# Gate and rank computations of two expert layers as separate events, and the last output in two transfers

## The diff under test

The event `gate0` becomes `gate0`, `pick0`, `norm0`; `gate1` becomes `gate1`, `prob1`, `pick1`; `rank` becomes `rank`, `rank_end`. Each carries its share of the former VectorE instructions, which are the same as before, and other events can be ordered between them. As `zz`, `ex`, `sel` and other small tiles are shared by both gates and both groups, the second group's `gate0` parts follow the first group's `norm0`, and the last experts' follow `norm0` and the first group's `rank_end`. The gates' exponentials are stages of ScalarE with a time of their own. The assumed costs, `GROUP_LEAD` and many numbers of `PRESSING` change, and with them the order of all events. The last output of each group leaves as two transfers of 128 KB, the first as soon as two of the four tiles are added.

```diff
--- before.py
+++ after.py
@@ -48,12 +48,12 @@
 USED = [4 * P, E0 * P, 9 * P] + [PIECE] * E1
 
 LAST = {0: 3, 1: 15, 2: 3}
-GROUP_LEAD = 3.8
+GROUP_LEAD = 3.9
 TABLE_LOAD = 1.3
 LOAD = 5.0
 ARRIVES = {"ctx": 4.5, "masks0": 5., "masks1": 5., "bias": 7., ("split", 0): 5.5, "split": 14.0, ("ln_stats", "x0"): 7.0, "bo_add": 10.0, "kbs_zero": 8.5}
 
-PRESSING = {'add0': 254, 'add1': -540, 'b3_add': -131, 'back': 243, 'bias': 172, 'bias_split': -413, 'bo_add': 366, 'ctx': -274, 'down0': 129, 'down1': -341, 'downr': 1630, 'gate0': -306, 'gate1': 767, 'hi1': 268, 'kblocks': 1032, 'kbs_zero': -623, 'ln_center': 4, 'ln_norm': -107, 'ln_plain': 862, 'ln_pow': 667, 'ln_stats': 644, 'lo1': 991, 'masks0': -184, 'masks1': 38, 'max': 160, 'nat': 679, 'negmax': 1540, 'onehot': 522, 'onehot_t': -718, 'out_norm': 873, 'plow': 928, 'plow_pool': -487, 'pv': 539, 'rank': 1369, 'scores': 158, 'sort_high': -349, 'sort_low': 692, 'spill': 356, 'split': 158, 'split_low': -1854, 'spots': -295, 'spread': 1018, 'square': 1246, 'stack': 173, 'turn': 727, 'up0': 128, 'up1': -352, 'v1': 615, 'vctx': 308, 'xsplit': -982}
+PRESSING = {'add0': 163, 'add1': -1064, 'b3_add': -30, 'back': 243, 'bias': 172, 'bias_split': -413, 'bo_add': 366, 'ctx': -274, 'down0': 115, 'down1': -291, 'downr': 1823, 'gate0': -287, 'gate1': 767, 'hi1': 270, 'kblocks': 1028, 'kbs_zero': -636, 'ln_center': 4, 'ln_norm': -91, 'ln_plain': 842, 'ln_pow': 329, 'ln_stats': 686, 'lo1': 991, 'masks0': -184, 'masks1': 38, 'max': 160, 'nat': 679, 'negmax': 1574, 'norm0': -306, 'onehot': 535, 'onehot_t': -718, 'out_norm': 658, 'pick0': -306, 'pick1': 767, 'plow': 928, 'plow_pool': -487, 'prob1': 767, 'pv': 539, 'rank': 1386, 'rank_end': 1002, 'scores': 158, 'sort_high': -349, 'sort_low': 692, 'spill': 356, 'split': 158, 'split_low': -1965, 'spots': -296, 'spread': 963, 'square': 1246, 'stack': 173, 'turn': 727, 'up0': 136, 'up1': -350, 'v1': -9, 'vctx': 316, 'xsplit': -982}
 SHARED = 6
 FILL = 1.6
 HOP = 0.17
@@ -143,7 +143,8 @@
 
     def experts1(g, normed, turned):
         chain([("xsplit", g)], normed)
-        gate = chain([("gate1", g), ("rank", g)], turned)
+        gate = chain([("gate1", g), ("prob1", g), ("pick1", g), ("rank", g), ("rank_end", g)], turned, ("norm0", 1),
+                     *[("rank_end", 0)] * g)
         spots = chain([("onehot", g)], gate, *[("back", 0, CH + TILES - 1)] * g)
         for j in range(3):
             for kind in ("sort_high", "sort_low"):
@@ -184,7 +185,7 @@
         e = attention(0, g, k0, e)
         also(e, ("bo_add", g))
         e = normed("x1", g, e)
-        e = experts0(g, e, chain([("gate0", g), ("spread", g)], e))
+        e = experts0(g, e, chain([("gate0", g), ("pick0", g), ("norm0", g), ("spread", g)], e, *[("norm0", 0)] * g))
         e = normed("x2", g, e)
         also(("ln_plain", "x2", g), ("vctx", 2))
         also(("turn", "x2", g), ("split_low", 2, 2))
@@ -254,14 +255,16 @@
     return {"up1": [("pe", 1.35), ("act", .6), ("dve", .69)],
             "down0": [("pe", 1.)], "add0": [("dve", .7)], "spread": [("dve", .4), ("pe", .4), ("act", .6)], "down1": [("pe", .67)],
             "split_low": [("pool", 1.25)], "plow_pool": [("pool", .95 if e[1:2] == (1,) else 1.22)], 
-            "lo1": [("pool", 1.17)], "xsplit": [("act", .6), ("pool", 1.2)], "rank": [("pe", .5), ("dve", 2.6)],
+            "lo1": [("pool", 1.17)], "xsplit": [("act", .6), ("pool", 1.2)], "rank": [("pe", .5), ("dve", 1.5)],
             "onehot": [("dve", 2.2)], "spill": [("dve", 1.2)], "sort_high": [("pe", .87), ("act", .6)], "sort_low": [("pe", .87), ("dve", .7)],
             "spots": [("pe", .25), ("act", .6)], "onehot_t": [("dve", .42)],
             "downr": [("pe", .72), ("act", .29), ("dve", .3)], "back": [("pe", .52)],
             "turn": [("pe", .95), ("act", 1.2 if e[1:2] in (("x1",), ("x3",)) else .6), ("dve", .69)], "v1": [("pe", .8), ("act", .65), ("dve", .69)], "bias_split": [("dve", 1.6)], "square": [("pe", 1.), ("dve", .69 if e[1:2] != ("v1",) else 1.45)],
             "negmax": [("dve", .6), ("pe", .3), ("act", .4)], "pv": [("pe", .3)], "out_norm": [("dve", .78)],
             "hi1": [("act", .62)], "add1": [("dve", 1.1 if e[2:] == (1,) else .7)], "ln_stats": [("dve", 1.28)],
-            "gate0": [("pe", 1.), ("dve", 4.0)], "gate1": [("pe", .9), ("dve", 3.5)],
+            "gate0": [("pe", .6), ("act", .25), ("dve", 1.4)], "pick0": [("dve", .95)], "norm0": [("dve", 1.4)],
+            "gate1": [("pe", .6), ("dve", .5), ("act", .25)], "prob1": [("dve", .65)], "pick1": [("dve", 1.9)],
+            "rank_end": [("dve", 1.3)],
             "ctx": [("pe", .9), ("act", .4), ("dve", 2.4)], "vctx": [("pe", .7), ("dve", 2.2 if e[1:] == (0,) else 1.8)], "bias": [("dve", .7)],
             "masks0": [("act", 1.)], "b3_add": [("pool", 1.27)], "ln_pow": [("pool", 1.5)], "masks1": [("act", .9)], "kbs_zero": [("pool", 3.6)], "bo_add": [("pool", 1.2)]}[k]
 
@@ -270,7 +273,7 @@
 
     if e[0] in ("kblocks", "max", "negmax", "scores", "plow", "plow_pool", "pv", "out_norm"):
         return e[2] // 2
-    if e[0] in ("gate0", "gate1", "spread", "up0", "up1", "hi1", "lo1", "down0", "down1", "add0", "add1", "bo_add", "b3_add",
+    if e[0] in ("gate0", "pick0", "norm0", "gate1", "prob1", "pick1", "rank_end", "spread", "up0", "up1", "hi1", "lo1", "down0", "down1", "add0", "add1", "bo_add", "b3_add",
                 "xsplit", "rank", "onehot", "sort_high", "sort_low", "spots", "onehot_t", "downr", "back", "spill"):
         return e[1]
     return e[2] if e[0] != "split_low" and len(e) > 2 else 0
@@ -278,7 +281,7 @@
 
 def reader(e):
 
-    return 1 if e[0] in ("max", "scores", "up1", "gate0", "gate1", "rank") else len(parts(e)) - 1
+    return 1 if e[0] in ("max", "scores", "up1", "gate1", "rank") else len(parts(e)) - 1
 
 
 def banks_of(e):
@@ -386,9 +389,6 @@
         engine, held = stages[e][s]
         if engine == "act":
             table = other_table(e) or table
-        if e[0] in ("gate0", "gate1") and engine == "dve":
-            order["act"].append(e)
-            clock["act"] = max(clock["act"], t + 1.0)
         if s == 0:
             first.setdefault(kind_of(e), []).append(e)
         else:
@@ -602,11 +602,11 @@
             [sem(f"{name}{l}") for l in range(2)] for name in ("up_mm", "act_ready", "hid_ready", "down_mm"))
         hi1_ready, lo1_ready, added0 = sem("hi1_ready"), sem("lo1_ready"), sem("added0")
         spread_split, spread_mm, spread_ready = sem("spread_split"), sem("spread_mm"), sem("spread_ready")
-        add_read = sem("add_read")
+        add_read, pair_added = sem("add_read"), sem("pair_added")
         in_slots, in_spill = sem("in_slots"), [sem("in_spill0"), sem("in_spill1")]
         routing_ready = sem("routing_ready")
         x_high, x_ready = sem("x_high"), sem("x_ready")
-        sel_ready, rank_mm, which_ready, pos_ready = sem("sel_ready"), sem("rank_mm"), sem("which_ready"), sem("pos_ready")
+        sel_ready, rank_mm, which_ready, pos_ready, ranked = sem("sel_ready"), sem("rank_mm"), sem("which_ready"), sem("pos_ready"), sem("ranked")
         onehot_ready, sorted_high_mm, sorted_low_mm = sem("onehot_ready"), sem("sorted_high_mm"), sem("sorted_low_mm")
         sorted_high, sorted_low = sem("sorted_high"), sem("sorted_low")
         spots_mm, spots_ready, onehot_t_ready = sem("spots_mm"), sem("spots_ready"), sem("onehot_t_ready")
@@ -722,9 +722,11 @@
                 for a, w in enumerate((wh, wl)):
                     sp.dma_start(spill_w[n % 2][:, a, :], w[:, bass.ds(r + first, PIECE)]).then_inc(in_spill[n % 2], 16)
             for g in range(G):
-                sp.wait_ge(add_read, nth[("add1", g, 1)])
-                sp.dma_start(out.rearrange("(g t p) d -> p g t d", g=G, p=P)[:, g], X[:, g]).then_inc(out_done, 16)
-            sp.wait_ge(out_done, 16 * G)
+                for i in range(2):
+                    sp.wait_ge(*((add_read, nth[("add1", g, 1)]) if i else (pair_added, g + 1)))
+                    tt = slice(2 * i, 2 * i + 2)
+                    sp.dma_start(out.rearrange("(g t p) d -> p g t d", g=G, p=P)[:, g, tt], X[:, g, tt]).then_inc(out_done, 16)
+            sp.wait_ge(out_done, 32 * G)
 
         @block.gpsimd
         def _(pool):
@@ -1077,8 +1079,8 @@
                 elif kind == "rank":
                     g = e[1]
                     pe.wait_ge(routing_ready, 2)
-                    pe.wait_ge(sel_ready, n)
-                    take(bank[e][0], pos_ready, n)
+                    pe.wait_ge(sel_ready, nth[("pick1", g)])
+                    take(bank[e][0], ranked, n)
                     one = onecol[:, 0:1].broadcast_to([P, P])
                     for t in range(T):
                         for t_ in range(t + 1):
@@ -1100,7 +1102,7 @@
                                               start=(t == 0), stop=(t == T - 1))
                     mm.then_inc(sorted_low_mm if low else sorted_high_mm, 1)
                 elif kind == "spots":
```

(22 more changed lines are left out.)

## The computation

```python
x = x + _L0_xattn_ref(_layernorm(x), ctx, ctx, ...)   # 16 heads of 8, over 64 context tokens
x = x + _L0_ffn_ref(_layernorm(x), ...)
x = x + _L1_xattn_ref(_layernorm(x), ctx, ...)        # causal self-attention, then cross-attention, relu layer
x = x + _L1_ffn_ref(_layernorm(x), ...)

# _L0_ffn_ref, its gate (8 experts, 2 chosen; all experts are computed, and one shared)
_, idx = top_k(logits + lb_bias, 2)
w = sigmoid(take_along_axis(logits, idx)); w = w / (sum(w) + 1e-6)

# _L1_ffn_ref, its gate (the best of 8 is taken, by probability; the eighth has no weights)
probs = softmax(x @ w_router)
topk_vals, topk_idx = top_k(probs, 2)
out = 2.0 * topk_vals[..., 0:1] * expert[topk_idx[..., 0]](x) + shared(x)
```

## Baseline

| | |
|---|---|
| median of three runs | 334.78 us (332.95 to 341.16) |
| profiled execution | 336.17 us, its span 334.0 us, mean granted TensorE clock 0.946 |
| PE busy | 290.1 us, 87% |
| DVE (VectorE) busy | 260.5 us, 78% |
| ACT (ScalarE) busy | 209.5 us, 63% |
| POOL (GpSimd) busy | 153.3 us, 46% |
| chain that ended last | PE 51%, DVE 33%, ACT 5%, issue 5%, POOL 4%, DMA 1% |

### Its profile

How to read it: one execution, slowest core, us unless ns; L and a number is a source line. 1 busy time by engine, 2 the same in 40 slices (tenths; PEclk the granted TensorE clock), 3 DMA queues, 4 the chain that set the end, 5 groups by cost and what they waited for, 6 DMA issues and landing times.

```text
span 334.0 us, 8921 instructions
## 1 busy us (share of the span) xinstructions
PE 290.1 (87%) x3475; PEld 223.0 (67%) x3475; DVE 260.5 (78%) x694; ACT 209.5 (63%) x442; POOL 153.3 (46%) x157
## 2 busy tenths in 40 slices
PE   4498858799999899989998998875898999999994
PEld 5455647656666646867776786643655999759993
DVE  4789986888675797879999387789599996894832
ACT  3564983446577658878768899134864558745561
POOL 9910899646642112435443354213422666432451
PEclk9999995789999999999998999599699999999998
DMA  7600213432600000000000000000003102040211
GB/s 244 260 2 1 81 43 128 149 93 88 222 0 2 0 2 2 2 2 4 2 0 3 2 2 3 2 0 2 1 3 132 61 2 97 2 180 10 96 36 32
DMA packets 6609, 16.64 MB, mean 50 GB/s; under 512 B 676, under 2 KB 2984, under 8 KB 6568
## 3 DMA queue, kind: packets, MB, share of 16 engines
q1 hardware_dynamic: 6568, 16.08, 14.0%
HBM read 10.83 MB, written 0.52 MB: 34 GB/s over the span
## 4 chain that ended last, share of the span: by engine, by line
PE 51%; DVE 33%; ACT 5%; issue 5%; POOL 4%; DMA 1%; SPq 0%; DVEq 0%; ACTq 0%
PE ps L808 8%; PE ps L809 6%; PE ps L810 6%; DVE MX L1400 6%; PE ps L1037 5%; DVE prl L667 3%; POOL prl L667 2%; DVE stat L1355 2%; PE ps L881 2%; PE ps L869 2%; PE ps L1129 2%; PE ps L870 2%; PE ps L1099 2%; PE ps L961 2%; DVE pr L1576 2%
## 5 line engine op out<-in xcount | busy, mean ns | idle before, releaser
L667 POOL TENSOR_TENSOR prl<-pr,prh 128x384 f16<-128x384 f32 (+1 forms) x48 | 49.4, 1031 | 77.0 <-ACT pr L1188 77.0
L1185 ACT ACTIVATE prh<-ps 128x384 f16<-128x384 f32 (+1 forms) x96 | 51.2, 533 | 16.4 <-PE ps L966 6.4
L1400 DVE TENSOR_REDUCE MX<-ps 128x8 f32<-128x512 f32 (+2 forms) x80 | 52.0, 683 | 7.2 <-PE ps L911 4.5
L672 POOL TENSOR_TENSOR prl<-pr,prh 128x512 f16<-128x512 f32 x28 | 32.7, 1172 | 43.6 <-ACT prh L1225 43.6
L777 POOL TENSOR_TENSOR wl<-wraw,wh 128x512 f16<-128x512 f32 (+1 forms) x30 | 34.2, 1161 | 13.2 <-DVE wh L1288 13.2
L667 DVE TENSOR_TENSOR prl<-ps,prh 128x384 f16<-128x384 f32 (+1 forms) x48 | 28.6, 596 | 6.7 <-ACT ps L1188 6.4
L1576 DVE TENSOR_TENSOR pr<-ps,hr 128x512 f32<-128x512 f32 x28 | 19.0, 686 | 11.9 <-ACT hr L1219 10.7
L819 PE MATMUL ps<-cst 128*128 128x128 f32 x120 | 22.7, 330 | 4.8 <-DMA cst<-in_const 4.2
L1188 ACT ACTIVATE ps<-ps 128x384 f32<-128x384 f32 (+1 forms) x48 | 25.7, 536 | 0.0
L1188 ACT ACTIVATE pr<-ps 128x384 f32<-128x384 f32 (+1 forms) x48 | 25.5, 532 | 0.0
L1219 ACT ACTIVATE hr<-ps 128x512 f32<-128x512 f32 x28 | 16.5, 597 | 13.6 <-PE ps L810 12.8
(11 more groups left out here) (256 smaller groups left out, 1051.8 us busy)
## 6 DMA issues: line engine op xcount, KB each, us to landing
wraw<-in_weights SPq DMA_DIRECT2D x8, 768.0 KB, 4.2
wraw<-wh SPq DMA_DIRECT2D x6, 384.0 KB, 2.6
wraw<-wl SPq DMA_DIRECT2D x6, 384.0 KB, 3.0
wraw<-in_weights SPq DMA_DIRECT2D x2, 576.0 KB, 7.1
rowb<-in_rows SPq DMA_DIRECT2D x1, 708.0 KB, 4.7
wd<-in_down SPq DMA_DIRECT2D x1, 576.0 KB, 7.3
X<-in_x SPq DMA_DIRECT2D x2, 256.0 KB, 4.6
picks<-in_spread SPq DMA_DIRECT2D x1, 512.0 KB, 5.4
```

The costliest lines, as they stand in the source:

```text
L667: return engine.tensor_tensor(prl[:, g, three, 0:width], whole, prh[:, g, three, 0:width], ALU.subtract)
L672: return engine.tensor_tensor(hlo[:, g, k % NPV, :], hh[:, g, k % 2, :], hhi[:, g, k % NPV, :], ALU.subtract)
L1185: nc.scalar.activation(high, src[:, 0:width], ACT.Exp, scale=SCALE[a]).then_inc(pr_ready, 1)
L1400: nc.vector.tensor_reduce(o, src[:].rearrange("p (h k) -> p h k", h=heads), AX_X, ALU.max).then_inc(max_read, 1)
```

## A guess before measuring

TensorE was taken to set the pace (87% busy), VectorE close behind. Waits 2.4 + exponentials 0.5 + output 0.3 - delays 0.5 = 2.7 us, so 334.8 - 2.7 = 332.1 us, range 326.5 to 338 us.

## Measured

Change in run time: +1.5%.

The changed kernel takes 340.3 us (median of 10 runs, 337.01 to 342.13), the kernel before 335.94 us (median of 10, 332.95 to 341.16). The ratio is 1.0148, with a 95% interval of 1.009 to 1.0206: slower by about 1.5%. The ratios here leave out disturbed runs (over 1.5% above the fastest of their kernel), the medians do not, so the two can differ by up to a per cent. The profiled execution took 341.7 us, with a span of 339.8 us and a mean granted clock of 0.938 (before: 336.17, 334.0, 0.946).

The account below looks back on a forecast made before the run.

Parts of the forecast that it names:

- a gate block holds back every tensor that the matmuls behind it need: VectorE's fixed order: a gate or rank block delays tensors TensorE needs; the second group's rank block runs some 4.0 us.
- whatever is put in between delays the weights or the route by its own length: Inside each gate, the longer chain after splitting: a cost, for which 0.5 us was taken back from the gain.
- The three TensorE waits: First and last experts: TensorE's waits on hidden product, turned low half and one-hot route, 2.4 us, counted as gain.
- The 1.0 us on the hidden product: First experts: TensorE waits 1.0 us for a hidden product, counted in full as gain.
- The 0.5 us on the low half: First experts: TensorE waits 0.5 us for a turned low half, counted in full as gain.
- the waits on the one-hot route: Last experts: TensorE waits 0.9 us for the one-hot route, counted in full as gain.
- The exponentials' idle time: Gates: VectorE idles 0.7 and 0.8 us while ScalarE takes exponentials; a third of 1.5 us, 0.5 us, counted as gain.
- The output in two transfers: Kernel's end: 256 KB take 2.8 us to land; half can leave two additions earlier, counted as 0.3 us gain.
- The further reordering: Attention and both expert stages: changed costs and priorities reorder everything, several microseconds either way, not priced.
- The strongest opposite case: One-hot route or attention low half lands behind other work; TensorE waits some 7 us more, clock falls, kernel takes 342 us.
- The chance of 0.09: Whole kernel: chance given to slower by over 2%, beside 0.76 for within 2% and 0.15 for faster by over 2%.

## Review

### Why the prediction was wrong

The forecast was 332.1 us, 2.7 us faster, in a range of 326.5 to 338 us. Measured were 340.3 us against 335.94 us, a ratio of 1.0148 (1.009 to 1.0206). It missed the direction and the range.

**The main cause.** Splitting the first experts' gate opened a gap in VectorE's order, and the planner put a weight cast of 0.96 us into it. Behind the gate stands the turned low half (what is left of the transposed input when it is rounded to f16), for which TensorE waits next. With only that cast moved back behind the first group's spread, the kernel took 335.76 us against 335.77 us (ratio 1.001, 0.996 to 1.006). With all the new instructions in the old order it took 334.21 us, and with that one cast moved into the gap there 341.82 us. The loss in the first experts is 6.2 us in the profiled executions (40.7 us against 34.5, from the second group's residual add behind the first attention to the first group's `add0`), and has these parts:

- The low half starts 2.8 us later, 12.55 us instead of 9.75 us after the residual add that opens the stage. Of this, 1.94 us are GpSimd's: the cast releases its three subtractions (3.38 us), and three small VectorE instructions beside them take 0.77, 0.83 and 0.89 us instead of about 0.18. With GpSimd held back until the gate was done they took 0.17 to 0.19 us, and the low half came 1.94 us earlier. The other 0.86 us are the cast itself, which holds its place in the timeline from 65.42 to 66.30 us.
- From the matmul that had waited to the first group's `add0` it takes 27.4 us instead of 24.0 us, 3.4 us more. TensorE had been idle for 3.8 us, and came back at 1.2 GHz until about 82.7 us. With the cast moved back the clock was at 2.4 GHz and the same stretch took 24.3 us. With filler matmuls in the gap, and nothing else changed, the clock stayed at 2.4 GHz, and the first experts took 38.3 us instead of 40.7 us, though the fillers held TensorE's real work up by another 3.2 us. How much of the 3.4 us is the clock's alone was not separated.

The Trainium skill, "SBUF — State Buffer", section "Who interferes with whom", says that VectorE instructions with two inputs in SBUF (the on-chip memory), beside a GpSimd instruction that reads SBUF, and casts, copies and `tensor_scalar` in a two-port mode, share a port pair with GpSimd, and that whoever comes second waits for the other's whole instruction, while a `tensor_reduce` does not contend. GpSimd's subtractions read both inputs from SBUF, so by that rule the two products should stall, the scalar addition too if it runs in such a mode, and the reduction not. The trace agrees: 0.77, 0.83 and 0.89 us for the three, and 0.19 us for the reduction between them.

**Step by step.**

- That a gate block holds back every tensor that the matmuls behind it need was right as a picture, and read only one way. I counted what the gap could let through for TensorE's good, and priced the opposite, "whatever is put in between delays the weights or the route by its own length", at 0.5 us. This is the step that failed. It left out that the low half, which the block held back, is delayed as well; it took the thing put in at its own length, where it also woke another engine; and it left out the clock. In place of 0.5 us stand 6.2 us.
- The three TensorE waits, 2.4 us, were to come back in full. The 1.0 us on the hidden product stands at 1.0 us in the traces of all eight kernels: its product follows the normalisation's shift and ends before the gate begins, so it never hung on the gate. The 0.5 us on the low half grew to 3.8 us. With the cast moved back and the low half put in front of the gate's last part, TensorE got it 1.6 us sooner, waited 1.18 us for the weights instead, and the first experts took 34.6 us, against 34.8 us with the cast moved back alone: both things were wanted here, and whichever went first, the other was waited for. In the last experts the waits on the one-hot route went from 0.9 us to 0.6 us, and a new wait of 1.0 us on the slots stood beside them.
- The exponentials' idle time, 0.5 us: VectorE's waits went from 0.7 us to 0.4 us in the first experts, and from 0.8 us to 1.2 us in the last. Nothing came back. In the first group's gate the 0.7 us were gained, and lost again a few instructions later: a cast of 128x32 took 0.94 us beside GpSimd's subtractions where it had taken 0.19 us. In the last gate the exponential, now a stage of ScalarE with a place of its own, stood behind a cast that waited for TensorE. ScalarE before (first row) and after (the other two):

```profile
284.95 0.23 ACT L1197 ACTIVATE ex<-zz 128x32 f32<-128x32 f32 x1
289.01 0.27 ACT L1254 CAST act<-ps 128x128 f16<-128x128 f32 x1 [1.71 <-PE ps L812]
...
290.58 0.23 ACT L1199 ACTIVATE ex<-zz 128x32 f32<-128x32 f32 x1
```

  VectorE had its input ready at 284.68 us before and at 288.29 us after, so the exponential began 0.3 us behind it before and 2.3 us behind it after.
- The output in two transfers, 0.3 us: about right. The sum took most of the landing time as fixed, and the last transfers, of 128 KB, took 1.8 us (the median of two) where the one of 256 KB had taken 2.3 us. From the last additions' start to the end it is 3.42 us against 3.82 us, 0.4 us gained.
- The further reordering "can move several microseconds either way": with the one cast moved back it moved nothing that the times show (335.76 us against 335.77 us). From the first group's `add0` to the end it is 241.6 us before and 241.8 us after, in part by chance, as the clock fell in different places. The last experts' gate and rank, split into five, took 10.7 us from `gate1` to the last slot of the second group where they took 8.8 us, and the later exponential is about as long as this difference.
- The strongest opposite case named a low half behind work that used to follow it, a wait of some 7 us, a fallen clock and 342 us. The wait was 3.8 us, and the low half that of the first experts' input and not of the attention; otherwise this is what happened. Its time, 342 us, lay outside my own range, which ended at 338 us, and so did the measured 340.3 us. The chance of 0.09 was for slower by over 2%, which the measured 1.5% (0.9 to 2.1%) does not clearly reach.

### What to carry to other kernels

A block that can't be interrupted also protects what stands right behind it: when you split one, ask first what a planner will put in the gap and who waits for the next thing behind it, and put that thing first or keep the gap shut. Price what goes in by what it releases as well as by its own length, since a cast of 0.96 us cost 2.8 us here through the engine that it set to work. And a wait on TensorE of some microseconds is to be counted with the clock behind it: 2.8 us of delay became 6.2 us here.

### What the runs showed of the hardware

- Three small VectorE instructions beside GpSimd's subtractions of 1.13 us each ended just behind one of these: 0.77, 0.83 and 0.89 us for work that takes 0.17 to 0.19 us alone. A cast of 128x32 from uint32 took 0.94 us instead of 0.19 us in the same way. A reduction and a reciprocal in the same chain kept 0.18 to 0.19 us.
- After 3.8 us of idleness TensorE worked at 1.2 GHz for 12 us though it was busy all the time. With fillers in the gap it stayed at 2.4 GHz, and 3.2 us of overlong fillers still left it 2.3 us ahead at the first group's `add0`.
- Kernels with the same order behind the first experts took 239.3 to 243.7 us for that rest. Between the shortest and the longest of these, 2.9 of the 4.4 us are two steps in the attention's stretches of lower clock (0.85 and 0.83 against 1.00). The kernel before alone ran between 332.22 and 341.17 us, so a gain of 2 or 3 us is hard to show here by times, while a stage's length in the trace shows it, as long as the clock in the stage is read with it.
